# Propagation over a graph in three passes over parts of the sum, with all columns, in place of two passes over halves of the columns

### What does this kernel compute?

```python
edge_index = jnp.stack([src, dst])          # 53,125 edges over N = 3125 nodes
x = x + gat(layernorm(x), edge_index, ...)  # also gives the edge counts and the degrees
x = x + ffn(layernorm(x), W_r, W_k, W_v, mu_r, mu_k)
# third layer, D = 1024
row, col = edge_index with a self edge for every node
h = einsum("nd,od->no", layernorm(x), W) + b
deg_inv_sqrt = deg ** (-0.5)
x = x + segment_sum((deg_inv_sqrt[row] * deg_inv_sqrt[col])[:, None] * h[col], row)
x = x + layernorm(x) @ W_expert[idx] + b_expert[idx]
return x
```

### Which lines change?

- `propagate` becomes `spread_nodes`. It goes over all 25 result tiles three times; each pass sums over a part of the source tiles (8, 9 and 8 of them) for all 1024 columns. A round is one result tile in one pass, 75 rounds in all. The first pass adds its sum to `x2` and stores it as `x3`; the others read `x3`, add and store it again.
- The counts of a round are loaded three rounds ahead, and are only those of the part's source tiles. Each is loaded and split once in the whole stage, where before it was twice.
- The rounded part and the rest of the first 8 tiles of `h` are made in the G pass of `mix_chain`, from the result in SBUF, into a region that both stages hold and that the weights of the even passes lay in. The other 17 tiles are loaded and split one by one in every other round of the pass before the one that needs them, into the buffer that this pass doesn't use.
- The loops of the stage are written out; before, they were loops over pairs of tiles with three tiles written out behind.

`reach(eng, sem, value)`, which both versions call, waits for the semaphore only where the value is above zero. Lines that are only `...` stand for removed or left-out lines.

```diff
@@ -477,45 +477,6 @@
...
-class Block2:
...
-def passes(eng, number, start, body):
...
@@ -1504,7 +1465,7 @@
 K_PASS, R_PASS, V_PASS, G_PASS = range(PASSES)
-def mix_chain(nc, sem, ident, x1, wk, wr, wv, wg, mu_r, mu_k, bias, dinv, xn, k, r, x2, h):
+def mix_chain(nc, sem, region, ident, x1, wk, wr, wv, wg, mu_r, mu_k, bias, dinv, xn, k, r, x2, h):
     weights, outs = (wk, wr, wv, wg), (k, r, x2, h)
@@ -1514,8 +1475,10 @@
             return sem("chain_" + name)
-        w_hi = sb("w_hi", [128, 2, KC, D], F32R)
-        w_lo = sb("w_lo", [128, 2, KC, D], F32R)
+        even_hi = region[:, 0:KC * D].rearrange("p (c d) -> p c d", d=D)
+        even_lo = region[:, KC * D:2 * KC * D].rearrange("p (c d) -> p c d", d=D)
+        w_hi = (even_hi, sb("w_hi", [128, KC, D], F32R))
+        w_lo = (even_lo, sb("w_lo", [128, KC, D], F32R))
         w_raw = sb("w_raw", [128, 2, D], F32)
@@ -1567,6 +1530,8 @@
         out_sem = [own("out0"), own("out1")]
...
         def split_step(s):
@@ -1736,7 +1701,7 @@
                         act.wait_ge(multiplied, (p - 1) * NB)
-                    nc.scalar.activation(w_hi[:, p % 2, c, :], w_raw[:, g % 2, :], ACT.Copy).then_inc(w_hi_made, 1)
+                    nc.scalar.activation(w_hi[p % 2][:, c, :], w_raw[:, g % 2, :], ACT.Copy).then_inc(w_hi_made, 1)
                 def round_x(s):
@@ -1759,6 +1724,10 @@
                     nc.scalar.activation(out, out, ACT.Square).then_inc(squared, 1)
+                def round_h(s):
+                    act.wait_ge(finished, s - V_PASS * NB + 1)
+                    nc.scalar.activation(even_hi[0:P, s - G_PASS * NB, :], out_sb[:, s % 2, :], ACT.Copy).then_inc(h_hi_made, 1)
                 for g in range(2):
@@ -1770,6 +1739,8 @@
                     evict(s)
+                    if 0 <= s - 1 - G_PASS * NB < FIRST:
+                        round_h(s - 1)
             @block.vector
@@ -1832,7 +1803,7 @@
                     dve.wait_ge(w_hi_made, g + 1)
-                    nc.vector.tensor_tensor(w_lo[:, p % 2, c, :], w_raw[:, g % 2, :], w_hi[:, p % 2, c, :].bitcast(F32),
+                    nc.vector.tensor_tensor(w_lo[p % 2][:, c, :], w_raw[:, g % 2, :], w_hi[p % 2][:, c, :].bitcast(F32),
                                             ALU.subtract).then_inc(w_lo_made, 1)
@@ -1850,6 +1821,8 @@
                             dve.wait_ge(bias_in, ROWS_SEM)
+                        if 2 <= t < FIRST + 2:
+                            dve.wait_ge(h_hi_made, t - 1)
                         nc.vector.scalar_tensor_tensor(out=out_sb[:, s % 2, :], in0=mu[:, 0, :], scalar=dinv[:, t:t + 1],
@@ -1863,6 +1836,14 @@
                     nc.vector.tensor_tensor(out_sb[:, s % 2, :], part[:, :], xa[:, s % 2, :], ALU.add).then_inc(finished, 1)
+                def rest_h(s):
+                    t = s - G_PASS * NB
+                    if not 0 <= t < FIRST:
+                        return
+                    dve.wait_ge(h_hi_made, t + 1)
+                    nc.vector.tensor_tensor(even_lo[0:P, t, :], out_sb[:, s % 2, :], even_hi[0:P, t, :].bitcast(F32),
+                                            ALU.subtract).then_inc(h_lo_made, 1)
                 nc.vector.memset(minus_half[:, :], -0.5).then_inc(half_set, 1)
@@ -1896,6 +1877,8 @@
                         normalise(s + 2)
+                    if s >= 2:
+                        rest_h(s - 2)
                     if s >= 1:
@@ -1956,7 +1939,7 @@
                             for m, (left, right) in enumerate(((x_hi, w_hi), (x_hi, w_lo), (x_lo, w_hi))):
-                                last = nc.tensor.matmul(acc[0:P, b, span], left[:, b, c, :], right[:, p % 2, c, span],
+                                last = nc.tensor.matmul(acc[0:P, b, span], left[:, b, c, :], right[p % 2][:, c, span],
                                                         start=(c == 0 and m == 0), stop=(c == KC - 1 and m == 2))
@@ -1967,182 +1950,192 @@
                     project(s)
-PIECE = 5
...
+SPANS = [(0, 8), (8, 17), (17, 25)]
+WIDEST = max(b - a for a, b in SPANS)
+FIRST = SPANS[0][1]
+TOURS = len(SPANS) * NB
+def spread_nodes(nc, sem, region, h, counts, dinv, many, x2, x3):
     with ExitStack() as ctx:
         def sb(name, shape, dt):
...
+            return ctx.enter_context(nc.sbuf_tensor("spread_" + name, shape, dt))
         def own(name):
...
+        half_hi, half_lo = region[0:P, 0:FIRST * D], region[0:P, FIRST * D:2 * FIRST * D]
+        even_hi = half_hi.rearrange("p (t d) -> p t d", d=D)
+        even_lo = half_lo.rearrange("p (t d) -> p t d", d=D)
+        odd_hi = sb("odd_hi", [P, WIDEST, D], F32R)
+        odd_lo = sb("odd_lo", [P, WIDEST, D], F32R)
+        hs_hi, hs_lo = (even_hi, odd_hi, even_hi), (even_lo, odd_lo, even_lo)
+        h_raw = sb("h_raw", [P, 3, D], F32)
+        cnt = sb("cnt", [P, 3, WIDEST, P], U16)
+        c_hi = sb("c_hi", [P, 2, WIDEST, P], F32R)
+        c_lo = sb("c_lo", [P, 2, WIDEST, P], F32R)
+        xin = sb("xin", [P, 3, D], F32)
+        out_sb = sb("out", [P, 2, D], F32)
+        acc = ctx.enter_context(nc.psum_tensor("spread_acc", [128, 2, D], F32))
...
         h_hi_made = own("h_hi_made")
         h_lo_made = own("h_lo_made")
...
         x3_out = [own("x3_out0"), own("x3_out1")]
...
         multiplied = own("multiplied")
         finished = own("finished")
...
+        counts3 = counts[0:NODES * NODES, :].rearrange("(t p s) o -> p t (s o)", p=P, s=NODES)
+        def place(n):
+            return divmod(n, NB)
+        def width(n):
+            first, last = SPANS[n // NB]
+            return last - first
+        def tile_round(q):
+            return 1 + 2 * q if FIRST + q < SPANS[1][1] else NB + 2 + 2 * (FIRST + q - SPANS[2][0])
+        def tiles_of(n):
+            return [q for q in range(NB - FIRST) if tile_round(q) == n]
+        def tile_place(q):
+            part = 1 if FIRST + q < SPANS[1][1] else 2
+            return part, FIRST + q - SPANS[part][0]
+        def stored(eng, n):
+            eng.wait_ge(x3_out[n % 2], ROWS_SEM * (n // 2 + 1))
         with nc.Block() as block:
             @block.sync
             def _(sp):
...
+                def load_counts(n):
+                    if n >= TOURS:
+                        return
+                    part, b = place(n)
+                    first, last = SPANS[part]
+                    reach(sp, c_lo_made, n - 2)
+                    rows_dma(sp, cnt[:, n % 3, 0:width(n), :], counts3[:, first:last, b * P:(b + 1) * P], cnt_in[n % 3])
+                def load_x(n):
+                    if n >= TOURS:
+                        return
+                    part, b = place(n)
+                    reach(sp, finished, n - 2)
+                    if part > 0:
+                        stored(sp, n - NB)
+                    rows_dma(sp, xin[:, n % 3, :], (x2 if part == 0 else x3)[b * P:(b + 1) * P], x_in[n % 3])
+                def load_tile(q):
+                    reach(sp, h_lo_made, q - 2)
+                    t = FIRST + q
+                    rows_dma(sp, h_raw[:, q % 3, :], h[t * P:(t + 1) * P], h_in[q % 3])
+                def store(n):
+                    part, b = place(n)
+                    sp.wait_ge(finished, n + 1)
+                    rows_dma(sp, x3[b * P:(b + 1) * P], out_sb[:, n % 2, :], x3_out[n % 2])
+                for n in range(3):
+                    load_counts(n)
+                    if n < 2:
+                        load_x(n)
+                for n in (0, 1):
+                    for q in tiles_of(n):
+                        load_tile(q)
+                for n in range(TOURS):
+                    load_counts(n + 3)
+                    for q in tiles_of(n + 2):
+                        load_tile(q)
+                    load_x(n + 2)
+                    if n >= 1:
+                        store(n - 1)
+                store(TOURS - 1)
+                stored(sp, TOURS - 2)
+                stored(sp, TOURS - 1)
             @block.scalar
             def _(act):
...
+                def round_counts(n):
+                    act.wait_ge(cnt_in[n % 3], ROWS_SEM * (n // 3 + 1))
+                    reach(act, multiplied, n - 1)
+                    nc.scalar.activation(c_hi[:, n % 2, 0:width(n), :], cnt[:, n % 3, 0:width(n), :], ACT.Copy
+                                         ).then_inc(c_hi_made, 1)
+                def round_tile(q):
+                    part, i = tile_place(q)
+                    act.wait_ge(h_in[q % 3], ROWS_SEM * (q // 3 + 1))
+                    if part == 2:
+                        act.wait_ge(multiplied, NB)
+                    nc.scalar.activation(hs_hi[part][:, i, :], h_raw[:, q % 3, :], ACT.Copy).then_inc(h_hi_made, 1)
+                round_counts(0)
+                for n in range(TOURS):
+                    if n + 1 < TOURS:
+                        round_counts(n + 1)
+                    for q in tiles_of(n):
+                        round_tile(q)
             @block.vector
             def _(dve):
...
+                def rest_counts(n):
```

(130 more changed lines are left out.)

### Where does the old version spend its time?

The page is one execution under the profiler, slowest core; times in us unless marked ns, Lnnn a source line. Parts: engine busy times, 40 slices in busy tenths (PEclk is TensorE's granted clock), DMA queues, the critical chain, the costliest instruction groups (busy, mean ns, idle before and its releaser), DMA issues. The chain is left out here.

```text
span 4192.1 us, 50977 instructions
## 1 busy us (share of the span) xinstructions
PE 3880.7 (93%) x18567; PEld 3195.5 (76%) x18567; DVE 2558.8 (61%) x3687; ACT 1385.6 (33%) x1419; POOL 1232.2 (29%) x539
## 2 busy tenths in 40 slices
PE   5999599999999999994999999999996997997999
PEld 3666488888888888884888888888884775785787
DVE  6999698898998978884664442333443333332554
ACT  1111365666666666662222211110002222222100
POOL 0466697997898971000000000000000000000000
PEclk7999799999999999997999999999997998998999
DMA  8666636227236465553665544664225667664222
GB/s 250 102 72 61 116 66 124 45 47 142 50 70 111 80 119 126 125 126 112 196 190 152 157 138 130 192 184 133 88 81 119 111 112 135 112 112 111 84 88 69
DMA packets 526977, 486.40 MB, mean 116 GB/s; under 512 B 373634, under 2 KB 423936, under 8 KB 524766
## 3 DMA queue, kind: packets, MB, share of 16 engines
q1 hardware_dynamic: 349966, 482.53, 47.3%
q0 software_dynamic: 176800, 1.07, 4.8%
HBM read 334.41 MB, written 135.33 MB: 112 GB/s over the span
## 5 line engine op out<-in xcount | busy, mean ns | idle before, releaser
L1397 POOL DMA_INDIRECT counts<-gat_add,gat_cell x425 | 1176.2, 2768 | 416.5 <-issue 260.1
L1474 PE MATMUL gat_acc<-gat_xp,gat_flipped 125*125 125x257 f32 x5000 | 1232.5, 384 | 3.7 <-DMA gat_xp<-xp 3.1
L1474 PEld LDWEIGHTS gat_acc<-gat_xp,gat_flipped 125*125 125x125 f32 x5000 | 887.1, 190 | 108.6 <-issue 2.5
L1959 PE MATMUL chain_acc<-chain_w_hi,chain_x_hi 128*125 128x512 f32 x1600 | 643.0, 402 | 16.1 <-DVE chain_w_lo L1835 16.1
L1959 PE MATMUL chain_acc<-chain_w_lo,chain_x_hi 128*125 128x512 f32 x1600 | 633.6, 396 | 0.0
L1959 PE MATMUL chain_acc<-chain_w_hi,chain_x_lo 128*125 128x512 f32 x1600 | 632.2, 395 | 0.0
L1024 ACT ACTIVATE gat_flipped<-gat_turned 125x375 f32<-125x375 f32 (+1 forms) x800 | 372.2, 493 | 516.9 <-PE gat_turned L1462 516.7
L1462 PEld LDWEIGHTS gat_turned<-ident,gat_wt 125*125 125x125 f32 x2500 | 401.7, 191 | 141.6 <-DVE gat_wt L1309 50.2
L1840 DVE TENSOR_TENSOR chain_x_lo<-chain_flat,chain_x_hi 128x1000 fp32r<-128x1000 f32 x100 | 120.0, 1200 | 624.0 <-ACT chain_x_hi L1745 624.0
L1462 PE MATMUL gat_turned<-ident,gat_wt 125*125 125x125 f32 x2500 | 407.9, 275 | 89.8 <-DVE gat_wt L1309 89.8
L1302 DVE SCALAR_TENSOR_TENSOR gat_wt<-gat_wt 125x3125 f32<-125x3125 f32 x100 | 341.5, 3415 | 77.7 <-ACT gat_wt L1012 75.8
(11 more groups left out here) (172 smaller groups left out, 4390.0 us busy)
## 6 DMA issues: line engine op xcount, KB each, us to landing
gat_cnt<-counts SPq DMA_DIRECT2D x50, 683.6 KB
prop_cnt<-counts SPq DMA_DIRECT2D x50, 683.6 KB
chain_xc<-x SPq DMA_DIRECT2D x50, 448.0 KB
gat_xp<-xp SPq DMA_DIRECT2D x15, 1456.0 KB
gat_xp<-xp SPq DMA_DIRECT2D x15, 1344.0 KB
gat_srow<-score_rows SPq DMA_DIRECT2D x14, 1367.2 KB
counts<-gat_eye SPq DMA_DIRECT2D x5, 2735.2 KB
gat_x<-in_x SPq DMA_DIRECT2D x25, 448.0 KB
```

The costliest lines, as they stand in the source:

```text
L1397: nc.gpsimd.indirect_dma_start(counts, bass.IndirectOffsetOnAxis(cell[:, q:q + 1], 0), add[:, q:q + 1], None, compute_op=ALU.add).then_inc ...
L1474: last = nc.tensor.matmul(acc[0:P, j, 0:C + 1], flipped[:, c % BUFS, b - START[c], :], xps[j][:, b, :], start=(b == 0), stop=(b == NB - 1))
L1959: last = nc.tensor.matmul(acc[0:P, b, span], left[:, b, c, :], right[:, p % 2, c, span], start=(c == 0 and m == 0), stop=(c == KC - 1 and ...
```

### How fast was the old version?

| | |
|---|---|
| median of 3 runs | 4221.48 us (4209.48 to 4226.61) |
| profiled execution, time / span | 4193.82 us / 4192.1 us |
| TensorE busy | 3880.7 us, 93% of the span |
| VectorE busy | 2558.8 us, 61% |
| ScalarE busy | 1385.6 us, 33% |
| GpSimd busy | 1232.2 us, 29% |
| moved by DMA | 486.40 MB, mean 116 GB/s |

### Did it help?

Run time went down by 1.6%.

| | before | after |
|---|---|---|
| median | 4224.05 us (4209.48 to 4226.93) | 4156.52 us (4146.14 to 4162.24) |
| ratio to before | | 0.9844, 95% interval 0.9813 to 0.9875 |
| span of the profiled execution | 4192.1 us | 4157.0 us |
| end of the projection's last matmul to end of the propagation's last | 3184.56 to 3846.12: 661.6 us | 3214.02 to 3810.42: 596.4 us |
| end of the propagation's last matmul to the next stage's first | 16.1 us | 17.9 us |

A forecast was written before the change was run, and what follows sets the result against it. TensorE was taken to bound the propagation; of 81 us lost at its two heads about 15 stay and 66 are gained, less 1 for a larger last store: 4221.5 - 65 = 4156. Predicted: 4157 us, 4134 to 4190.

The forecast's parts named there:

- TensorE bounds the stage, and its work stays: Propagation: TensorE sets the time, busy throughout in steady state; its 2500 matmuls stay, worth 580 us.
- The second head vanishes: Start of the propagation's second column half: 35 us lost there go, as the next part's h is made beside the running pass.
- The first head shrinks: Propagation's start: of 46 us lost there, about 15 stay, as a round wants 8 of 25 source tiles.
- The first matmul after some 12.5 us, and 2.5 us for the clock: Propagation's start: counts 4.5 us, rounding 0.9, rest 1.1; first matmul 12.5 us after the projection's last; clock return adds 2.5.
- The larger last store: End of the propagation: a larger last store gives 1 us of the gain back.
- DMA dense but under the limit: First pass: counts 712, x and x3 1306, h 444 engine-us; 154 us on 16 engines against 186 of matmul, 83%.
- The strongest way to the other side: Propagation: tripled x and x3 traffic and late stores hold 75 rounds over 8.7 us, not 7.7; about 4230 us; slower: 0.03.

### Why was the prediction right?

The forecast was 4157 us (4134 to 4190) with 0.92 for faster; measured were 4156.52 us, 0.9844 of the time before (0.9813 to 0.9875). That the median came within 0.5 us is luck, as the interval is 26 us wide. The cause of the gain is that TensorE no longer waits for h at the heads of the propagation. The stage `propagate`, after the change `spread_nodes`, holds 2500 matmuls of 0.232 us, 580 us. Before, it took 661.6 us from the projection's last matmul on, so 81 us were lost at the heads of the two column halves; after, it takes 596.4, and 16 us are lost. Of the 81 us, 63.5 were waits of TensorE for pieces of h, and most of the rest was matmuls at the lower clock between them (0.50 granted in all windows of 10 us from 3530 to 3560 us); after, its only wait in the stage is 11.5 us for the first counts. With all of h again loaded and split at the heads of the three passes, the kernel took 4188.98 us against 4191.44 of the kernel before on the same chip (ratio 1.0002, 0.9992 to 1.0012).

- **TensorE bounds the stage, and its work stays.** Right. It is busy in all of 180, 204 and 181 us within the three passes, with 770, 881 and 778 matmuls, 0.232 to 0.234 us each where it was 0.232. Halving the work on the counts is worth nothing by itself, since ScalarE and VectorE weren't the limit.
- **The second head vanishes.** Right. No wait of TensorE is left between passes. Where the tiles of the second and third part were loaded and split at the pass's head instead, TensorE waited 22.2 and 18.1 us and the stage grew by 43.1 us. It is the making ahead that pays, not the number of passes: three passes without it have three heads.
- **The first head shrinks.** Right. It was 46 us by the forecast's reading, and what is left of it is about 16, so 30 were gained. With the first 8 tiles of h loaded and split at the head instead of in the projection, the stage was 17.4 us longer; this much is due to h made in the projection. The other 12 or 13 us stay gained when these tiles are loaded at the head, and no run parts them further. The first pass needs only 8 of the 25 source tiles: the counts reach ScalarE in 3.5 us, not 8.3, their rounding and rest take 1.0 + 1.2 us where they took 2.8 + 3.4, and of h a whole first pass needs 4.1 MB, where a half of the columns needed 6.4.
- **The first matmul after some 12.5 us, and 2.5 us for the clock.** About right. It came after 11.5 us. In the 7.5 us behind it TensorE issued 21 matmuls in the records, some 11 fewer than at 0.232 us each, which is 2.6 us at the lower clock. The other 2.3 us of the 16.4 weren't traced to a cause; most of it is spread over the 75 rounds, which take 7.46 us with 32 matmuls and 8.35 us with 36, 582 us in all instead of 580. The Trainium skill (TensorE: Matmul & The Clock Gate, Loop structure matters more than you think) says that a long wait for DMA between matmuls drops the clock, and that evictions beside dense matmuls don't. The trace agrees: 0.50 is granted right behind the 11.5 us in which TensorE waited for the first counts to be loaded and split, and 1.00 in the windows of 180, 204 and 181 us within the passes, where VectorE evicts a result every round.
- **The larger last store.** Forecast 1 us; from the last matmul to the next stage's first it is 1.8 us more (17.9 against 16.1). The rounding of h costs the projection nothing: 1234 us in both.
- **DMA dense but under the limit.** The side of the limit was right, the size wrong: the forecast sized 83% for the first pass, and measured were 71%. Two terms were off. It counted the loads of all 17 later tiles of h (444 engine-us, microseconds of one of the 16 DMA engines) in the first pass, where the kernel loads only the 9 tiles of the second part; with 9 the forecast's own prices give 76%. And its price of large packets, 51 engine-us per MB, was read from a stretch of the projection by dividing its busy share by its bytes. One store of 0.512 MB more per round cost 21 engine-us, 42 per MB. With that price and 9 tiles the sum gives 67%, so something else, the counts most likely, cost more than the forecast had for it. Much the same high price, 28 engine-us per store, used again for the kernel that stores every result three times, forecast 50 us of slowdown, and there was none: DMA was busy 100% of the time at 311 GB/s in the first pass, with TensorE still full. The second store more raised the share by 0.11 where the first raised it by 0.18, so shares can't be added up as far as the limit. The Trainium skill (DMA: Bandwidth & Descriptors, Specifications) gives about 358 GB/s as one core's limit at HBM. Windows of 20 us showed up to 343 GB/s here, and one of 10 us showed 361, both in the kernel that stores three times; the 180 us of its first pass stayed at 311.
- **The strongest way to the other side**, rounds of over 8.7 us because of the tripled traffic of x and x3, about 4230 us: it didn't come. With 38.4 and with 76.8 MB more written the stage took 596.3 us each time, against 596.4.

The sum was 81 lost, 15 kept, 1 given back at the end: 65 us. The stage gained 65.2, less 1.8 at its end. The medians differ by 67.5, which the interval of the ratio (53 to 79 us) doesn't tell from 65. In another set of runs, where the kernel before took 4190.56 us, the new kernel with each result stored twice took 4129.09 us, 61.5 us less.

### What carries over to other kernels?

Where TensorE is full in the steady state, look at the heads: count the matmuls of the stage, multiply by their spacing, and take that from the stage's length; what is left is all that a reordering can win. If a part's operand doesn't fit beside its predecessor's, cut the sum into more and smaller parts, so that the next part can be made while this one runs; more passes over the output are paid in DMA, so check that share first. To price a transfer for such a check, add one and read the share twice, instead of dividing share by bytes in a mixed stretch; and do it near the load that the new kernel will have, as the price fell from 21 to 13 engine-us between the first store more and the second. Count in each pass only what that pass loads.

### What did the runs show of the hardware?

- A mix of loads (250-byte runs of counts, 4 KB rows) and stores went up to 311 GB/s over 180 us, and 343 GB/s over 20 us, with the 16 DMA engines busy 100% of the time. A TensorE-bound stage with two to three rounds of buffers lost nothing to it (596.3 us). It was not expected that a mean share of 1.00 would still be free. What the stage asked for, by its tiles and the length of its rounds, was some 7% above what was moved in the first pass and about equal to it in the others (an estimate), so this shows a stage at the limit, and none that stays above it.
- The same first stage, with the same code, took 29 us longer in one profiled execution than in another, nearly half of the effect measured here. It is not scatter from run to run: the kernel before took 4209 to 4227 us in the four runs of the comparison and 4183 to 4197 us in all 20 runs on the two chips of the experiments, and the profile before, at 4193.82 us, is like the latter. 26 of the 29 us are longer waits of TensorE for VectorE in the first stage (115.5 against 89.8 us); what causes them stays open. So differences of whole spans between executions of different sets of runs can't be read as the effect of a change; the length of the propagation was the same within 0.1 us in three kernels with equal passes.
